# Two transformer blocks with conditioned norms on one core: second batch earlier in the prologue, projection in the next slot

## The chip, the core and the metric

The kernel runs on one core of one Trainium2 chip. The metric is the device time of one execution in microseconds (us); lower is better. Five engines run their own instruction queues in order and wait for one another through semaphores: TensorE (PE in the profile, its weight loads PEld), VectorE (DVE), ScalarE (ACT), GpSimd (POOL), and SyncE (SP), which only issues DMAs here.

## The reference

Two DiT blocks, one after the other, on x of shape (8, 128, 144), float32; 16 heads of width 9, hidden width 576. Each block, with its own weights:

```python
ada = silu(c) @ W_ada + b_ada
m0, m1, m2, m3, m4, m5 = split(ada, 6)
h = layernorm(x) * (1 + m1) + m0
q, k, v = split(h @ W_qkv + b_qkv, 3)        # 16 heads of 9
a = softmax(q k^T / 3) v
x = x + m2 * (a @ W_proj + b_proj)
h = layernorm(x) * (1 + m4) + m3
x = x + m5 * (gelu(h @ W_fc1 + b_fc1) @ W_fc2 + b_fc2)
```

## The kernel before

The 128 rows of a batch lie on the 128 partitions. `B` is 8 batches, `L` is 2 layers, `n` counts batches over both layers, `q` counts norms: within a layer norms 0 to 7 are the attention's and norms 8 to 15 the MLP's (norm 8 + b belongs to batch b). Matmuls that need more than one pass of accuracy split their operands into a high and a low part; hence `high_part` on ScalarE (L464), then `low_part` on GpSimd (L393 to L395), then `transpose_h` on TensorE (L878) and its eviction `evac_ht` (L470, for attention) or `evac_htm` (L526, for the MLP).

The attention of a layer is a software pipeline of slots `i` = 0 to 9 (`LAST`). In slot i, TensorE transposes the keys and queries of batch i + 1 (`transpose_k` L899, `transpose_q` L911), and runs two interleaved groups of score matmuls: `pair_x` (the scores from which the maximum of batch i is taken, second half, with the scores to exponentiate of batch i - 1, first half) and `pair_y` (second half of batch i - 1, first half of batch i + 1). VectorE takes the row maximum of each half (`neg_max` L721), which is put into the queries as two more columns (`split_max` L729, L730), so `pair_y` of slot i waits for the maximum of `pair_x`: both write the same bank S1. ScalarE exponentiates (`exp_half` L506). `values` (L999) multiplies by V. Between the pairs TensorE runs the qkv projection of batch i + 2 (`qkv` L889).

The output of batch b passes through a chain of steps in slot b + 2: `transpose_ot` (L1014, ahead of `pair_x`), `normalise` on VectorE (L738, L741), `transpose_o` (L1020, between the pairs), `evac_o` on ScalarE (L519), `project` (L1028, after `pair_y`), `gate` on VectorE (L748), `add_residual` on GpSimd (L399). In the next slots the second norm of that batch follows: `stats` on VectorE (L644, L645), which waits for the residual, `inv_std` on GpSimd (L376, L377), `scale_mlp` and `shift_mlp` on VectorE (L651, L661), `high_part`, `low_part`, `transpose_h`. Which norms a slot handles stands in `norms(i)`: i + 3 for i < 4, then 7 and 8 in slot 4, 9 in slot 5, 10 in slot 6, 11 in slot 7, 12 and 13 in slot 8, 14 in slot 9; the statistics are taken at the end of the slot before. From key batch 5 on, the keys are evicted by ScalarE (`evac_kt` L488) instead of VectorE (L715).

`keep_warm` (L872) multiplies a tile of zeros into a spare bank; it computes nothing. The prologue computes the conditioning for the first three batches with matmuls (`first_mods`), sends the rest through DRAM (`ada_columns`, `store_ada`, `load_mods`), and starts the first batches. `low_weights` on GpSimd (L350 to L361) computes the low parts of the next weights in pieces between the slots' work.

The order of the work is that of the code: each engine has a `slot(l, i)` function, and one function per step.

## Time and profile before

| | us |
|---|---|
| median of 3 runs | 178.86 |
| lowest, highest | 178.30, 179.44 |
| the profiled execution's own time | 178.4 |
| its span in the profile | 176.5 |
| granted TensorE clock in it | 0.998 of full speed |

The profile is of one execution; its span begins with the first instruction and ends with the last. In the timeline a row is start, duration, engine, line, operation, output<-input, shape, count, and in brackets the idle time of the engine just before it and what ended it. In the chain of work that ended last a row is start, the time for which the piece held the end, engine and line. Successive instructions of one engine overlap in part, so the step from one start to the next is often shorter than the duration.

### The profile page before, as it was taken

The numbers are of one execution on the slowest core, as the hardware profiler recorded it, in microseconds if no ns is written. First come the engines' busy times: TensorE is split into PE (matmuls) and PEld (weight loads), VectorE is DVE, ScalarE is ACT, GpSimd is POOL, SyncE is SP. The second block draws the span as 40 slices with busy tenths as digits, with TensorE's granted clock in tenths as the row PEclk, the third lists the DMA queues.
The fourth block names the chain that finished last, engine by engine and source line by source line (L and its number), as shares of the span: only waits on it lengthen the run. The fifth ranks groups of instructions, "written<-read, shape, count | busy, mean of one in ns | idle before, by whom it ended". The sixth has DMA issues, their size and how long they took to land.

```text
span 176.5 us, 5028 instructions
## 1 busy us (share of the span) xinstructions
PE 159.5 (90%) x1823; PEld 129.2 (73%) x1823; DVE 114.3 (65%) x307; ACT 117.6 (67%) x237; POOL 95.0 (54%) x259
## 2 busy tenths in 40 slices
PE   7998988999898999879897989999999999888993
PEld 6575876777786767668675878878787767677893
DVE  6669478896796765345165987977977775433222
ACT  3346578898798866673566656978899667664220
POOL 8469578668542758644777353566454425440000
PEclk9999999999999999999999999999999999999999
DMA  5939513134233200045000002330330000000111
GB/s 138 302 126 241 210 25 100 59 104 90 84 100 107 97 4 2 4 126 189 0 0 0 6 0 61 119 96 14 100 102 4 0 4 0 4 0 19 34 35 51
DMA packets 10134, 12.15 MB, mean 69 GB/s; under 512 B 878, under 2 KB 9718, under 8 KB 10110
## 3 DMA queue, kind: packets, MB, share of 16 engines
q1 hardware_dynamic: 9790, 11.76, 22.5%
q8 instruction: 15, 0.25, 0.6%
q10 hardware_dynamic: 320, 0.07, 0.2%
q14 instruction: 9, 0.07, 0.1%
HBM read 11.01 MB, written 0.81 MB: 67 GB/s over the span
## 4 chain that ended last, share of the span: by engine, by line
PE 60%; DVE 17%; POOL 8%; issue 7%; ACT 6%; POOLq 0%; DVEq 0%; ACTq 0%
DVE nm L721 9%; PE S L1045 8%; PE S L931 8%; PE bank L999 8%; PE bank L1063 8%; PE bank L1028 4%; PE bank L878 4%; PE bank L899 3%; ACT Pr L506 3%; PE S L872 3%; PE bank L983 3%; PE bank L889 3%; PE bank L911 2%; PE bank L1014 2%; POOL rstd L377 2%
## 5 line engine op out<-in xcount | busy, mean ns | idle before, releaser
L721 DVE TENSOR_REDUCE nm<-S 128x8 f32<-128x1024 f32 x32 | 38.8, 1218 | 2.8 <-PE S L922 2.3
L506 ACT ACTIVATE Pr<-S 128x1024 f32<-128x1024 f32 x32 | 32.8, 1026 | 3.5 <-PE S L931 3.2
L393 POOL TENSOR_TENSOR HS<-hf,HS 128x128 fp32r<-128x128 f32 x29 | 13.3, 459 | 35.2 <-ACT HS L464 35.1
L931 PE MATMUL S<-Q2T,KT 32*128 32x128 f32 x256 | 21.1, 282 | 4.1 <-DVE nm L721 3.0
L931 PEld LDWEIGHTS S<-Q2T,KT 32*128 32x128 f32 x256 | 16.9, 185 | 10.3 <-ACT Pr L506 7.0
L1063 PE MATMUL bank<-w,GE 128*128 128x144 f32 (+1 forms) x160 | 22.7, 289 | 1.0 <-DVE HS L686 0.9
L1045 PE MATMUL S<-HTM,w 128*128 128x512 f32 x80 | 23.0, 413 | 0.1
L1063 PEld LDWEIGHTS bank<-w,GE 128*128 128x128 f32 (+1 forms) x160 | 21.1, 190 | 2.2 <-ACT GE L536 1.4
L922 PE MATMUL S<-KT,Q1T 27*128 27x128 f32 x256 | 19.8, 283 | 0.5 <-DVE KT L715 0.5
L999 PE MATMUL bank<-Pr,V 128*32 128x128 f32 x512 | 18.3, 277 | 1.2 <-ACT Pr L506 1.0
L377 POOL TENSOR_TENSOR rstd<-veps,mhalf 128x1 f32<-128x1 f32 x32 | 17.8, 556 | 2.7
L889 PE MATMUL bank<-wq,HT 128*128 128x432 f32 x64 | 16.5, 379 | 0.4 <-ACT HT L470 0.2
L464 ACT CAST HS<-hf 128x144 fp32r<-128x144 f32 x32 | 10.1, 317 | 9.7 <-DVE hf L661 6.6
L878 PE MATMUL bank<-ident_r,HS 128*128 128x128 f32 x96 | 13.9, 254 | 2.9 <-POOL HS L395 1.5
L536 ACT ACTIVATE GE<-S 128x512 f32<-128x512 f32 (+1 forms) x20 | 11.2, 602 | 7.9 <-PE S L1045 7.9
L922 PEld LDWEIGHTS S<-KT,Q1T 27*128 27x128 f32 x256 | 15.6, 185 | 0.9 <-issue 0.6
L999 PEld LDWEIGHTS bank<-Pr,V 128*32 128x32 f32 x512 | 12.5, 109 | 4.7 <-ACT Pr L506 2.3
L1045 PEld LDWEIGHTS S<-HTM,w 128*128 128x128 f32 x80 | 13.8, 188 | 2.5 <-ACT GE L536 0.4
L376 POOL TENSOR_SCALAR veps<-mv 128x1 f32<-128x1 f32 x32 | 7.4, 230 | 14.4 <-DVE mv L645 12.4
L878 PEld LDWEIGHTS bank<-ident_r,HS 128*128 128x128 f32 x96 | 10.0, 140 | 5.4 <-issue 3.9
L479 ACT CAST QK<-bank 128x576 fp32r<-128x576 f32 x16 | 10.6, 661 | 4.6 <-PE bank L889 4.6
L754 DVE TENSOR_TENSOR tmp<-bank,MOD 128x144 f32<-128x144 f32 x16 | 4.9, 307 | 12.8 <-PE bank L1063 12.8
(103 smaller groups left out, 330.6 us busy)
## 6 DMA issues: line engine op xcount, KB each, us to landing
MOD<-ada_scratch SPq DMA_DIRECT2D x12, 432.0 KB, 3.7
MOD<-ada_scratch SPq DMA_DIRECT2D x2, 864.0 KB, 6.9
wada<-in_w_ada SPq DMA_DIRECT2D x4, 216.0 KB, 4.4
raw<-in_w_fc SPq DMA_DIRECT2D x2, 288.0 KB
w<-in_w_fc SPq DMA_DIRECT2D x2, 288.0 KB
out_x<-X SPq DMA_DIRECT2D x8, 72.0 KB, 1.6
raw_q<-in_w_qkv SPq DMA_DIRECT2D x2, 216.0 KB
X<-in_x SPq DMA_DIRECT2D x1, 360.0 KB, 5.4
```

Of the source, the lines that this page charges most:

```text
L377: nc.gpsimd.tensor_tensor(rstd[:, q % 2:q % 2 + 1], veps[:, q % 2:q % 2 + 1], mhalf[:], ALU.pow).then_inc(rstd_done, 1)
L393: nc.gpsimd.tensor_tensor(hs[:, LO_A:LO_A + P], h[:, 0:P], hs[:, 0:P].bitcast(F32), ALU.subtract)
L506: nc.scalar.activation(Pr[:, half * HALF:(half + 1) * HALF], S2[:], ACT.Exp, scale=SCALE).then_inc(exp_done[half], 1)
L536: nc.scalar.activation(GE[0:rows, g, m, :], fc1_bank[(MT * g + m) % 4][0:rows, :], ACT.Gelu_apprx_tanh).then_inc(gelu_done, 1)
L721: nc.vector.tensor_reduce(nm[:, n % 2, half * H // 2:(half + 1) * H // 2], s1_bank(b, half)[:].rearrange("p (h t) -> p h t", t=T), AX.X, A ...
L878: last = nc.tensor.transpose(b5[:, k * T:(k + 1) * T].bitcast(F32R), HS[:, q % 2, k * P:(k + 1) * P], ident_r[:])
L889: last = nc.tensor.matmul(b5[:, 0:3 * C], HT[:, h, :], wq[:, w, :], start=(k == 0), stop=(k == 3))
L922: last = nc.tensor.matmul(s1_bank(b, half)[:, k * BANK + g * T:k * BANK + (g + 1) * T], Q1T[r, n % 2, c], KT[r, n % 3, c], start=True, sto ...
L931: last = nc.tensor.matmul(S2[:, k * BANK + g * T:k * BANK + (g + 1) * T], KT[r, n % 3, c], Q2T[r, c], start=True, stop=True)
L999: last = nc.tensor.matmul(b7[HP * g:HP * (g + 1), half * T:(half + 1) * T], V[:, n % 4, HP * h - ODD * k:HP * (h + 1) - ODD * k], Pr[:, p ...
L1045: last = nc.tensor.matmul(fc1_bank[k % 4], w1[:, l, w, m * P:(m + 1) * P], HTM[:, g, h, :], start=(s == 0), stop=(s == 3))
L1063: last = nc.tensor.matmul(fc2_bank(l, b)[:, 0:C], GE[0:rows, g, m, c:c + T], w2[0:rows, m, :], start=(m == 0), stop=(m == MT - 1))
```

## The change

1. Prologue. The batch after the first is taken forward: its X is loaded earlier, `transpose_h(1)` writes a bank of its own, and its `qkv` runs ahead of the first scores instead of behind them. Its low part moves from GpSimd to VectorE, its key eviction from VectorE to ScalarE, and the clearing of `o` from VectorE to GpSimd. `keep_warm` is called with other counts.
2. Slots. `transpose_ot` and `project` move between the pairs, behind `qkv`. `project` of batch b = 0 to 4 runs in slot b + 3 instead of b + 2, and so do its `gate` and `add_residual`; `transpose_o` moves behind `values`; `evac_o` moves ahead of the first exponential. Batches 5 to 7 keep slot b + 2.
3. Second norm. In slots 6 and 7, `transpose_h` of norms 9 and 10 moves between the pairs, in place of one of two `keep_warm` matmuls there, and its eviction behind the first exponential. From slot 5 on, `scale_mlp` and `shift_mlp` come behind the second `neg_max` instead of ahead of `low_qk`, and `high_part` at the slot's end instead of ahead of the second exponential (in slot 7 just behind it).

The diff, cut to its core:

```diff
         def split_norms(i):
-            return (norms(i), []) if i == B else (norms(i)[0:1], norms(i)[1:])
+            return (norms(i), []) if i >= B else ([q for q in norms(i) if q < B], [q for q in norms(i) if q >= B])
...
 # GpSimd, slot
                 for q in norms(i):
                     low_part(q0 + q)
-                if 0 <= i - 2 < B:
+                if 0 <= i - 3 < B - 3:
+                    add_residual(n - 3, i - 3)
+                if i >= B - 1:
                     add_residual(n - 2, i - 2)
...
 # GpSimd, prologue
+            link(nc.gpsimd.memset(o[:], 0.0))
+            nc.gpsimd.memset(o[:, C:C + 1], 1.0)
...
-            low_part(1)
             inv_std(2)
...
 # ScalarE, slot
-                for q in transposes(i)[0:1]:
+                for q in transposes(i)[0:1] if not B - 2 <= i < B else []:
...
                     evac_q1(n0 + i + 1)
+                if 0 <= i - 3 < B - 3:
+                    evac_o(n0 + i - 3)
...
                     exp_half(n0 + i - 1, 0)
+                if B - 2 <= i < B:
+                    evac_htm(q0 + transposes(i)[0], n0 + transposes(i)[0] - B)
                 if 0 <= i + 2 < B:
                     split_qkv(n0 + i + 2)
-                if 0 <= i - 2 < B:
+                if i in (B, LAST):
                     evac_o(n0 + i - 2)
                 for q in split_norms(i)[0]:
                     high_part(q0 + q)
...
                     exp_half(n0 + i - 1, 1)
+                if i == B - 1:
+                    high_part(q0 + norms(i)[0])
                 if 0 <= i < B:
                     evac_q2(n0 + i)
+                if i == B - 1:
+                    evac_o(n0 + i - 2)
...
-                for q in split_norms(i)[1]:
+                for q in split_norms(i)[1] if i != B - 1 else []:
                     high_part(q0 + q)
...
 # VectorE, slot
-                if 0 <= i - 2 < B:
+                if i == LAST:
                     normalise(n - 2)
                 if 0 <= i < B and (l > 0 or i > 0):
                     neg_max(i, n, 1)
...
                     split_max(n)
+                if 0 <= i - 3 < B - 3:
+                    gate(n - 3, i - 3)
+                if 0 <= i - 2 < B - 1:
+                    normalise(n - 2)
...
                 for q in split_norms(i)[1]:
                     scale_mlp(q0 + q, l, q - B)
                     shift_mlp(q0 + q, l, q - B)
-                if 0 <= i - 2 < B:
+                if i >= B - 1:
                     gate(n - 2, i - 2)
                 for q in norms(i + 1) if i < LAST else [2 * B - 1]:
                     stats(l, q)
...
 # TensorE, slot
-                if 0 <= i - 2 < B:
-                    transpose_ot(l, i - 2, n - 2)
                 if 0 < i < B and (l > 0 or i > 1):
                     pair_x(i, n)
-                if i == B:
-                    fc1(l, 0, 0)
                 if i > 0 and 0 <= i + 2 < B:
                     qkv(l, i + 2, q0 + i + 2, n + 2)
                 if B - 2 <= i < B:
-                    pe.wait_ge(ht_evac, q0 + i + 4)
-                    keep_warm(b5, 2)
+                    pe.wait_ge(ht_evac, q0 + transposes(i)[0])
+                    transpose_h(q0 + transposes(i)[0])
                 if 0 <= i - 2 < B:
+                    transpose_ot(l, i - 2, n - 2)
+                if i == B:
+                    fc1(l, 0, 0)
+                if 0 <= i - 3 < B - 3:
+                    project(l, i - 3, n - 3)
+                if B - 2 <= i < B:
+                    pe.wait_ge(kt_evac, min(n + 2, n - i + B))
+                    keep_warm(b6, 1)
+                if i in (B, LAST):
                     transpose_o(n - 2)
...
                     for half in range(2):
                         values(i - 1, n - 1, half)
+                if 0 <= i - 2 < B - 3:
+                    transpose_o(n - 2)
+                if i == B - 1:
+                    project(l, i - 2, n - 2)
...
 # TensorE, prologue
             transpose_k(0, 0, 0)
             transpose_q(0, 0)
-            transpose_h(1)
+            pe.wait_ge(lo_done, 1)
+            qkv(0, 1, 1, 1)
             first_scores(0)
             pe.wait_ge(h_ready, 3)
-            keep_warm(b4, 1)
-            qkv(0, 1, 1, 1)
             ada_columns(1)
             keep_warm(b6, 3)
```

TensorE's queue in slot 4 of layer 0, before, from the end of `pair_x` (the rows of S<-Q2T,KT and S<-KT,Q1T are the pairs):

```order
L931 MATMUL S<-Q2T,KT 128x128 x2
L922 MATMUL S<-KT,Q1T 128x128 x2
L889 MATMUL bank<-wq,HT 128x432 x4
L1020 MATMUL bank<-consts,o 128x128 x2
L931 MATMUL S<-Q2T,KT 128x128 x2
```

and after the change, where `transpose_ot` (L1043) and `project` (L1059) stand there:

```order
L959 MATMUL S<-Q2T,KT 128x128 x2
L950 MATMUL S<-KT,Q1T 128x128 x2
L917 MATMUL bank<-wq,HT 128x432 x4
L1043 MATMUL bank<-consts,OT 128x4x32 x2
L1059 MATMUL bank<-wp,oT 128x144 x2
L959 MATMUL S<-Q2T,KT 128x128 x2
```

The projection has moved from behind `pair_y` to ahead of it, and is that of the batch before.

VectorE's queue in slot 5 of layer 0, before, from the second-half maximum to the next slot's (scale, shift, then `low_qk`, the first-half maximum, `gate`, `stats`, `normalise`):

```order
L721 TENSOR_REDUCE nm<-S 128x8
L729 CAST QK<-nm 128x4x4
L730 TENSOR_TENSOR QK<-nm,QK 128x4x4
L651 SCALAR_TENSOR_TENSOR h1m<-X,mv,MOD 128x144
L661 SCALAR_TENSOR_TENSOR hf<-h1m,rstd,MOD 128x144
L707 TENSOR_TENSOR QK<-bank,QK 128x32x9
L721 TENSOR_REDUCE nm<-S 128x8
L748 TENSOR_TENSOR tmp<-bank,MOD 128x144
L644 BN_STATS bst<-X 128x6
L645 BN_AGGR mv<-bst 128x2
L738 RECIPROCAL rs<-bank 128x16
L741 TENSOR_TENSOR o<-bank,rs 128x144
```

and after:

```order
L740 TENSOR_REDUCE nm<-S 128x8
L748 CAST QK<-nm 128x4x4
L749 TENSOR_TENSOR QK<-nm,QK 128x4x4
L769 TENSOR_TENSOR tmp<-bank,MOD 128x144
L759 RECIPROCAL rs<-bank 128x16
L762 TENSOR_TENSOR o<-bank,rs 128x144
L726 TENSOR_TENSOR QK<-bank,QK 128x32x9
L740 TENSOR_REDUCE nm<-S 128x8
L666 SCALAR_TENSOR_TENSOR h1m<-X,mv,MOD 128x144
L676 SCALAR_TENSOR_TENSOR hf<-h1m,rstd,MOD 128x144
L659 BN_STATS bst<-X 128x6
L660 BN_AGGR mv<-bst 128x2
```

Gate and normalise have moved ahead of the first-half maximum; scale and shift (h1m, hf) have moved behind it, right ahead of the statistics of the next norm.

ScalarE's queue in slot 5 of layer 0, before, from the first exponential to the next key eviction:

```order
L506 ACTIVATE Pr<-S 128x1024
L479 CAST QK<-bank 128x2x16x18
L481 COPY V<-bank 128x16x9
L519 COPY oT<-bank 128x256
L464 CAST HS<-hf 128x144
L506 ACTIVATE Pr<-S 128x1024
L500 CAST Q2T<-bank 128x512
L526 CAST HTM<-bank 128x3x128
L513 COPY OT<-bank 128x256
L488 CAST KT<-bank 128x512
```

and after:

```order
L512 ACTIVATE Pr<-S 128x1024
L485 CAST QK<-bank 128x2x16x18
L487 COPY V<-bank 128x16x9
L512 ACTIVATE Pr<-S 128x1024
L506 CAST Q2T<-bank 128x512
L532 CAST HTM<-bank 128x3x128
L519 COPY OT<-bank 128x256
L470 CAST HS<-hf 128x144
L494 CAST KT<-bank 128x512
```

The high part of the second norm (HS<-hf) has moved from ahead of the second exponential to the slot's end, behind the eviction of OT.

## Rows read from the trace of the kernel before

**Rows 1.** The page's first parts: engines' shares, and TensorE's granted clock.

```profile
PE 159.5 (90%) x1823; PEld 129.2 (73%) x1823; DVE 114.3 (65%) x307; ACT 117.6 (67%) x237; POOL 95.0 (54%) x259
...
PEclk9999999999999999999999999999999999999999
```

**Rows 2.** The chain that ended last, slots 3 to 4 of layer 1.

```profile
117.13 1.24 DVE nm L721
...
118.50 0.33 PE S L931 x2
...
119.63 0.56 PE bank L1028 x4
...
122.27 0.24 PE bank L1014 x2
...
123.19 1.24 DVE nm L721
```

**Rows 3.** The timeline of VectorE, layer 1, slots 5 to 7.

```profile
129.37 1.23 DVE L721 TENSOR_REDUCE nm<-S 128x8 f32<-128x1024 f32 x1
130.63 0.18 DVE L729 CAST QK<-nm 128x16 fp32r<-128x16 f32 x1
...
130.95 0.36 DVE L651 SCALAR_TENSOR_TENSOR h1m<-X,mv,MOD 128x144 f32<-128x144 f32 x1
131.35 0.37 DVE L661 SCALAR_TENSOR_TENSOR hf<-h1m,rstd,MOD 128x144 f32<-128x144 f32 x1
131.63 0.45 DVE L707 TENSOR_TENSOR QK<-bank,QK 128x288 fp32r<-128x288 f32 x1
132.00 1.22 DVE L721 TENSOR_REDUCE nm<-S 128x8 f32<-128x1024 f32 x1
133.13 0.30 DVE L748 TENSOR_TENSOR tmp<-bank,MOD 128x144 f32<-128x144 f32 x1
133.35 0.30 DVE L644 BATCH_NORM_STATS2 bst<-X 128x6 f32<-128x144 f32 x1
133.68 0.18 DVE L645 BATCH_NORM_AGGREGATE mv<-bst 128x2 f32<-128x6 f32 x1
135.03 0.26 DVE L738 RECIPROCAL rs<-bank 128x16 f32<-128x16 f32 x1 [1.17 <-PE bank L1014]
...
135.67 1.22 DVE L721 TENSOR_REDUCE nm<-S 128x8 f32<-128x1024 f32 x1
...
141.60 1.23 DVE L721 TENSOR_REDUCE nm<-S 128x8 f32<-128x1024 f32 x1
```

**Rows 4.** Timelines of ScalarE, GpSimd and VectorE: the second norm's hand-overs, layer 1, slot 7.

```profile
143.99 0.31 ACT L464 CAST HS<-hf 128x144 fp32r<-128x144 f32 x1 [1.14 <-DVE hf L661]
...
144.37 0.46 POOL L393 TENSOR_TENSOR HS<-hf,HS 128x128 fp32r<-128x128 f32 x1 [3.52 <-ACT HS L464]
...
145.11 0.49 POOL L399 TENSOR_TENSOR X<-X,tmp 128x144 f32<-128x144 f32 x1
...
145.63 0.31 DVE L644 BATCH_NORM_STATS2 bst<-X 128x6 f32<-128x144 f32 x1 [0.27 <-POOL X L399]
```

**Rows 5.** The chain that ended last, in the prologue behind the first scores.

```profile
14.70 0.43 PE bank L872
15.12 0.79 PE bank L889 x4
```

**Rows 6.** Timelines of GpSimd and ScalarE, layer 0, slots 3 and 4.

```profile
40.20 0.96 POOL L419 MEMSET GE<- 128x1024 f32 x1
...
45.01 0.31 ACT L464 CAST HS<-hf 128x144 fp32r<-128x144 f32 x1 [0.78 <-POOL hf L388]
```

**Rows 7.** The timeline of ScalarE, layer 1, slot 4: the eviction of o.

```profile
124.86 0.39 ACT L519 COPY oT<-bank 128x256 f32<-128x256 f32 x1
```

**Rows 8.** The chain that ended last, layer 1: the first pair of slot 8.

```profile
146.29 0.59 PE S L931 x7
```

**Rows 9.** The timeline of GpSimd, layer 0, slot 7: low parts of the next weights.

```profile
65.16 1.53 POOL L357 TENSOR_TENSOR wq<-raw_q,split_lo 128x128 fp32r<-128x128 f32 x4
```

More of the change, by code:

```diff
@@ L301, in _ @@
             load_qkv(0)
+            load(X[:, 1:FIRST_NORMS, :], x[1:FIRST_NORMS, :, :].rearrange("b t c -> t b c"), x_in[1])
             load_ada(0, 1)
-            for k, (b0, b1) in enumerate(((1, FIRST_NORMS), (FIRST_NORMS, B))):
-                load(X[:, b0:b1, :], x[b0:b1, :, :].rearrange("b t c -> t b c"), x_in[k + 1])
+            load(X[:, FIRST_NORMS:B, :], x[FIRST_NORMS:B, :, :].rearrange("b t c -> t b c"), x_in[2])
             sp.wait_ge(wada_cleared, 2)
@@ L833, in _ @@
             link(nc.vector.tensor_scalar(neg_low[:], low_row, -1.0, None, ALU.mult))
-            modulate_first(0)
+            scale_first(0)
+            shift_first(0)
+            dve.wait_ge(x_in[1], 16)
+            link(nc.vector.bn_stats(bst[:, 1, :], X[:, 1, :]))
             low_part(0)
-            stats(0, 1)
+            nc.vector.bn_aggr(mv[:, 1, :], bst[:, 1, :]).then_inc(stats_done, 1)
             low_weights_first()
-            modulate_first(1)
+            scale_first(1)
+            shift_first(1)
             stats(0, 2)
+            low_part(1)
             low_qk(0)
-            modulate_first(2)
+            scale_first(2)
             evac_kt(0)
-            link(nc.vector.memset(o[:], 0.0))
-            nc.vector.memset(o[:, C:C + 1], 1.0)
+            shift_first(2)
             stats(0, 3)
             neg_max(0, 0, 0)
+            low_qk(1)
             neg_max(0, 0, 1)
-            low_qk(1)
             split_max(0)
-            evac_kt(1)
             for l in range(L):
@@ L877, in transpose_h @@
                 for k in range(3):
-                    last = nc.tensor.transpose(b5[:, k * T:(k + 1) * T].bitcast(F32R),
+                    last = nc.tensor.transpose(ht_bank(q)[:, k * T:(k + 1) * T].bitcast(F32R),
                                                HS[:, q % 2, k * P:(k + 1) * P], ident_r[:])
@@ L1094, in slot @@
                     transpose_k(l, i + 1, n + 1)
-                for q in transposes(i)[0:1]:
+                for q in transposes(i)[0:1] if not B - 2 <= i < B else []:
                     if 1 <= q <= B:
@@ L1146, in slot @@
                         values(i - 1, n - 1, half)
+                if 0 <= i - 2 < B - 3:
+                    transpose_o(n - 2)
+                if i == B - 1:
+                    project(l, i - 2, n - 2)
             pe.wait_ge(warm_ready, 1)
-            spare = fc1_bank[3]
-            keep_warm(spare, 9)
+            spare = fc1_bank[2]
+            keep_warm(spare, 8)
             pe.wait_ge(silu_done, 1)
@@ L1153, in _ @@
             first_mods(1)
-            ada_columns(0)
-            keep_warm(spare, 1)
+            keep_warm(spare, 3)
             pe.wait_ge(ident_ready, 1)
             transpose_h(0)
-            keep_warm(spare, 2)
+            ada_columns(0)
             qkv(0, 0, 0, 0)
             first_mods(2)
+            transpose_h(1)
             keep_warm(spare, 2)
@@ L1174, in _ @@
             transpose_h(2)
-            pe.wait_ge(max_done[1], 1)
-            keep_warm(spare, 2)
+            pe.wait_ge(kt_evac, 2)
+            keep_warm(b6, 2)
             transpose_q2(0, 0)
```

24 lines of the change are left out of this document (17 added, 7 removed).

## The prediction

> **What bounds the kernel now.** I read the page's shares first. TensorE is busy 90% of the span at the full granted clock, no slice below it, and VectorE and ScalarE are busy about two thirds each [rows 1]. With shares that near to one another the order of the waits decides, so next comes the chain of work that ended last. In a steady slot it stays on TensorE but for one gap: from the start of the second-half maximum to the first matmul of the second pair, 118.50 - 117.13 = 1.37 us. TensorE fills that gap with qkv and two transposes; the rest of the slot (6.06 us from maximum to maximum) is TensorE alone [rows 2]. So work moved into the gap is worth something up to the gap's length, and what makes the maximum itself late costs in full.
>
> In slots 5 to 7 another ring closes, and the timelines show it. VectorE scales and shifts the second norm right behind the maximum, and ScalarE, waiting 1.14 us for it, makes the high part ahead of the second exponential [rows 3, 4]. The steps between slots are 6.30 and 5.93 us there [rows 3]. GpSimd waits up to 3.52 us for the high part and adds the residual only behind its low part; VectorE waits 0.27 us for that add in its statistics [rows 4]. That small wait is the place to watch.
>
> **The change part by part.**
>
> *Prologue.* Behind the first scores TensorE no longer runs a warming matmul (0.43 us) and the second batch's qkv (0.79 us) [rows 5]: 1.22 us at most. The transposes that follow still wait for `low_qk` of that batch, now between two maxima instead of behind both, so one maximum of 1.2 us or so goes out of their way. GpSimd's first low weights start later, because ScalarE now evicts the second batch's HT ahead of the high weights; `low_part(1)` leaves GpSimd. I take -0.8 us, between 0.4 and 1.2. The moved load of X is due earlier than before, `ada_columns(0)` behind one transpose delays the modulation loads by about that transpose and the qkv ahead of nothing; both are wanted only in the first slots, so I cost them at 0, and at 0.5 us if that cover is gone. Clearing `o` on GpSimd lies ahead of its first wait and costs nothing.
>
> *Slots 2 to 4.* `transpose_ot` (0.24) and `project` (0.56) leave the path; qkv, `transpose_ot` and `project` in the gap need 0.79 + 0.24 + 0.56 = 1.59 us against 1.37, so 0.22 sticks out; `transpose_o` comes behind `values`, which I price like `transpose_ot`, 0.24 [rows 2, 5]. Sum -0.80 + 0.22 + 0.24 = -0.34 a slot. ScalarE gives some of it back: `evac_o` (0.39 us) stands ahead of the first exponential, for which the second pair waits [rows 7], and with `project` gone the second half of `values` meets the second exponential still running. I take half, -0.17, for slots 3 and 4 (bounds 0 and -0.34), and -0.3 for slot 2, which only loses the transpose ahead of its pair. That is -0.65 in each layer. In layer 0 slot 4 also waited 0.78 us for GpSimd, which had cleared GE (0.96 us) behind a late residual [rows 6]. Now the residual there is of an earlier batch and done sooner; I take -0.25 of it here, and the rest below.
>
> *The new ring.* `add_residual` of batch i - 3 now runs in slot i, one slot later than before, and the statistics at the end of that slot need it. On GpSimd it stands behind the slot's `low_part`, that waits for the high part, this stands at the end of ScalarE's slot and needs scale and shift, and these have moved behind gate, normalise and the first-half maximum. VectorE's queue is in order, so its next second-half maximum waits behind the statistics. From maximum to maximum, by the steps between starts: maximum 1.26, split 0.32, gate 0.22, normalise 0.64, `low_qk` 0.37, first-half maximum 1.13, scale 0.40, shift 0.37 [rows 3]; hand-over 0.03, high part to low part 0.38, low part to add 0.74, add to statistics 0.52 [rows 4]; statistics 0.33 + 0.18 [rows 3]. Sum 6.89 us. From slot 5 to 6 that is +0.59 against 6.30; from 6 to 7, where `low_qk` falls away, 6.52 against 5.93, again +0.59. From slot 4 to 5 it is +0.71 against 129.37 - 123.19 = 6.18 in layer 1 [rows 2, 3]; in layer 0 that step had the 0.78 us of [rows 6] in it, so there I take +0.2. The stall that goes (the exponential behind the high part) is thus replaced by one on VectorE that is longer.
>
> *Slot 7 to 8.* Batch 5 keeps its slot, but its `project` now comes last, behind `evac_o`, which comes behind the high part of norm 11 and the eviction of Q2. From the maximum: 1.26 + 0.32 + 0.22 + 0.64 + 0.40 + 0.37 + 0.03 = 3.24 to the high part [rows 3, 4], 0.31 for it, 0.39 each for Q2 (priced like `evac_o`) and `evac_o` [rows 4, 7], `project` 0.56 and `transpose_h` 0.36 (priced by two transposes of 0.24, three being issued) [rows 2]: 5.25 us against 146.29 - 141.60 = 4.69 [rows 3, 8]. So +0.55 a layer, bounds 0 and 1.2.
>
> *Slot 8.* The residual of batch 5 came 1.18 us ahead of that pair [rows 4, 8]; now it comes behind it, and norm 13 waits for it. In layer 1 most of this was slack: +0.2. In layer 0 GpSimd has 1.53 us of low weights between that add and the next `inv_std` [rows 9], so the slack is used up: +1.0, bounds 0 and 1.4.
>
> One `keep_warm` matmul fewer in each of slots 6 and 7 saves nothing, since VectorE is waited for there; with the stall gone it would be some 0.2 us.
>
> *The sum.* Layer 0: -0.8 - 0.65 - 0.25 + 0.2 + 0.59 + 0.59 + 0.55 + 1.0 = +1.23. Layer 1: -0.65 + 0.71 + 0.59 + 0.59 + 0.55 + 0.2 = +1.99. Together +3.2 us. The profiled execution took 178.4 us (its span 176.5, with 1.9 around it) and the median of the runs is 178.86; from the one I get 181.6, from the other 182.1, and I say 181.9.
>
> **The rivals.** First, the new ring doesn't bind, because the residual's wait is short beside other slack, as its 0.27 us of before would have it. Then only the gains stand: -0.8 - 0.65 - 0.25 in layer 0, -0.65 in layer 1, and in both the second exponential no longer waits for the high part, at most 1.14 us in a slot [rows 4], of which ScalarE's own queue leaves perhaps 0.2 a layer. Sum -2.75 from 178.6, midway between the two times: 175.9 us. For it speaks that TensorE is the busiest engine [rows 1]; against it that each link of the ring is an in-order queue.
>
> Second, the lateness of layer 0 is absorbed where the layers meet, in work that waits for weights and the second half of the MLP. Then only layer 1's +2.0 is left, less a part of it at the end: 178.6 + 1.8 = 180.4 us, no change. The chain, on which the last batch's steps follow one another in both layers, speaks against it.
>
> Third, slower still. TensorE waits longer in slots 5 to 7, and the clock, at full speed in every slice now [rows 1], falls to the lower of its two levels there. A slot has 6.06 - 1.37 = 4.7 us of TensorE outside the gap [rows 2]; one such slot at half speed in each layer, half hidden by VectorE's wait, adds 4.7 us: 186.6. Against it: a slot's stall is near 1 us, and the transposes and warming matmuls lie in it. The Trainium skill, TensorE: Matmul & The Clock Gate, section "HAM oscillation — how this bites in real kernels", says that TensorE, idle between bursts, is set back to half clock and starts each burst slow. No run shown here has such a stretch.
>
> **How the numbers follow.** The forecast has 0.48, the first rival 0.22, the second 0.22, the third 0.08. A measurement of this kernel can tell about 1%, which is 177.1 to 180.6 us around the median: faster 0.22, within 0.22, slower 0.56. The range reaches from the middle of the first rival's case, 175.9, to 184.2, the forecast with the upper bounds of slots 7 and 8 (2 x 0.65 + 0.4 and some 0.6 of the prologue); what is left out is half of the first rival and the third.
>
> **What would show it.** VectorE's statistics in slots 4 to 6 should wait for GpSimd's residual by 0.4 to 1.7 us each, not 0.27; second-half maxima should stand 6.9 and 6.5 us apart in slots 5 to 7 and below 6 before; first scores should stand where they were and the first pair 0.8 us earlier. In layer 0 the second-half maximum of slot 4 should come 1.7 us earlier, and the last exponential of the layer about 1.2 us later than before. The forecast is wrong if the statistics find the residual done, or if the maxima are evenly below 6.1 us apart to slot 7.

## The result and the profile after

The changed kernel takes **182.05 us** (median of 4 runs, 181.09 to 182.31) beside 178.82 (178.3 to 179.44) for the kernel before on the same chip: ratio 1.0156, 95% interval 1.0117 to 1.0196. It is slower by 1.6%, as forecast, and the median is 0.15 us from the forecast. That it comes so near is luck: the runs below show that two errors cancelled in that sum.

The page of the profiled execution (182.06 us, span 180.3) answers [rows 1]; its fourth part gives the shares of the chain that ended last.

```profile
PE 160.4 (89%) x1817; PEld 130.0 (72%) x1817; DVE 112.4 (62%) x307; ACT 118.5 (66%) x238; POOL 93.8 (52%) x258
...
PEclk9999999999999999999998799999999999999999
...
PE 47%; DVE 23%; POOL 10%; issue 9%; ACT 7%; DMA 1%; DVEq 0%; POOLq 0%; ACTq 0%
```

In the kernel before the same line was

```profile
PE 60%; DVE 17%; POOL 8%; issue 7%; ACT 6%; POOLq 0%; DVEq 0%; ACTq 0%
```

Two things are new in this trace. The chain spends 23% of the span on VectorE instead of 17%, and 47% on TensorE instead of 60%, although no engine's share of busy time has grown; and two slices, the 22nd and 23rd of 40, lie below the full clock.

The chain itself, layer 0, slots 5 to 6, answers [rows 2]. Columns: start, duration, engine, tile and line.

```profile
47.12 0.32 DVE bst L659
47.57 1.22 DVE nm L740
50.22 1.22 DVE nm L740
51.74 0.38 DVE hf L676
52.15 0.33 ACT HS L470
52.55 0.46 POOL HS L396
53.32 0.46 POOL X L402
53.80 0.32 DVE bst L659
54.24 1.22 DVE nm L740
```

In a slot of [rows 2] the chain lay on TensorE but for the maximum. Here it has no TensorE step at all: maximum, first-half maximum, modulation, high part, low part, residual, statistics, next maximum. That is the ring of the prediction, link by link. The waits view shows two hand-overs of the ring (columns: engine, what waited, what for, us in total, times, longest). GpSimd's waits for the high part cost nothing by themselves, and they were as long before; VectorE's waits for the residual have grown, from 3.0 us to 13.5, of which 10.1 lie in six places of the ring:

```profile
POOL HS L396 <- ACT HS L470: 34.5, 25, 4.0
...
DVE bst L659 <- POOL X L402: 13.5, 11, 1.7
```

The timeline of VectorE in layer 1, slots 4 to 5, shows one of these six, with waits of 1.67 to 1.69 us (slots 4 to 6 of both layers); in [rows 4] such a wait took 0.27 us:

```profile
131.34 0.31 DVE L659 BATCH_NORM_STATS2 bst<-X 128x6 f32<-128x144 f32 x1 [1.68 <-POOL X L402]
131.68 0.18 DVE L660 BATCH_NORM_AGGREGATE mv<-bst 128x2 f32<-128x6 f32 x1
131.78 1.20 DVE L740 TENSOR_REDUCE nm<-S 128x8 f32<-128x1024 f32 x1
```

The steps from one second-half maximum to the next (start to start, from the timelines of VectorE; the row "first residual" is the first experiment below):

| layer, kernel | 1→2 | 2→3 | 3→4 | 4→5 | 5→6 | 6→7 |
|---|---|---|---|---|---|---|
| 0, before | 7.14 | 6.06 | 6.22 | 6.73 | 6.30 | 5.98 |
| 0, after | 6.89 | 5.72 | 5.90 | 7.01 | 6.67 | 6.30 |
| 0, first residual | 6.90 | 5.72 | 5.90 | 6.49 | 6.05 | 5.24 |
| 1, before | 6.78 | 6.07 | 6.06 | 6.18 | 6.30 | 5.93 |
| 1, after | 6.54 | 5.71 | 5.90 | 7.01 | 6.68 | 6.29 |
| 1, first residual | 6.55 | 5.71 | 5.92 | 6.24 | 6.10 | 4.98 |

Up to slot 4 the change wins 0.16 to 0.36 us a step; from there it loses 0.28 to 0.83.

**Where the 3.8 us went.** The spans differ by 180.3 - 176.5 = 3.8 us. The last exponential of layer 0 starts at 70.64 instead of 69.69 (+0.95), although the second-half maximum of slot 1 stands 0.72 earlier. The last one of layer 1 starts at 153.29 instead of 149.50 (+3.79), so behind it nothing more is lost. But between the layers something is: the second-half maximum of layer 1's slot 0 is late by the same 0.95 (97.61 instead of 96.66), that of slot 1 starts at 106.62 instead of 104.28, +2.34, and so 1.39 us went between the maxima of layer 1's slots 0 and 1, where the code on TensorE is the same. The windows of that place (columns: stretch, its length, busy us and instructions of PE, PEld, DVE, ACT and POOL, granted clock, DMA share and GB/s) show why:

```profile
96.00:97.00 1.00, 0.78 (x11) 0.74 (x11) 0.62 (x2) 0.33 (x1) 0.81 (x3) 1.00 0.00 0
97.00:98.00 1.00, 1.00 (x17) 0.91 (x18) 0.39 (x1) 0.64 (x2) 0.72 (x3) 0.78 0.00 0
98.00:99.00 1.00, 1.00 (x4) 0.93 (x3) 1.00 (x2) 0.00 (x0) 0.92 (x2) 0.50 0.04 8
...
100.00:101.00 1.00, 1.00 (x7) 1.00 (x6) 0.37 (x2) 0.98 (x3) 0.57 (x2) 0.51 0.00 0
101.00:102.00 1.00, 1.00 (x12) 0.78 (x11) 0.52 (x2) 0.86 (x2) 0.21 (x2) 1.00 0.00 0
```

and TensorE's timeline ahead of it:

```profile
94.93 0.54 PE L927 MATMUL bank<-ident_r,QK 128*128 128x128 f32 x4 [0.51 <-DVE QK L726]
...
96.22 0.42 PE L906 MATMUL bank<-ident_r,HS 128*128 128x128 f32 x3 [0.75 <-POOL HS L398]
...
97.50 1.78 PE L917 MATMUL bank<-wq,HT 128*128 128x432 f32 x4
99.09 2.32 PE L1094 MATMUL bank<-w,GE 128*128 128x144 f32 x10
```

For over 3 us the granted clock is 0.50, the lower of TensorE's two levels. The same two groups of matmuls, qkv and fc2, took 1.05 and 1.39 us before:

```profile
96.55 1.05 PE L889 MATMUL bank<-wq,HT 128*128 128x432 f32 x4
97.45 1.39 PE L1063 MATMUL bank<-w,GE 128*128 128x144 f32 x10
```

The waits of 0.51 and 0.75 us ahead of it stand in the trace of the kernel before as well, of the same length, and there the clock stayed at full speed. Of the four executions of the changed kernel three show a mean clock of 0.988 to 0.991 and took 182.0 to 182.3; the one at 0.998 took 181.09.

The kernel before is not free of such falls. Beside the experiments below it was run 40 times: 26 executions at a mean clock of 0.998 or more took 178.09 to 179.17 (median 178.50), and 14 at 0.990 took 179.33 to 180.21 (median 179.64), 1.1 us more. No trace shows where the clock fell in those 14. So the fall is not shown to come from the change; that it came in three of four executions here and in 14 of 40 there may be chance.

Between the two traces it is 0.95 + 1.39 + 1.45 = 3.79 us: layer 0's own loss, the clock where the layers meet, and layer 1's own loss from slot 1 to slot 8 (3.79 - 2.34).

### The profile page after: what moved, and what is told of

The parts are those of the page before. It is cut to its first block, busy times and chain, and to the rows that moved or that the text cites. A ratio compares the mean times of both kernels' runs of the same rounds, so it can differ in the third digit from the quotient of the medians.

```text
span 180.3 us, 5050 instructions
## 1 busy us (share of the span) xinstructions
PE 160.4 (89%) x1817; PEld 130.0 (72%) x1817; DVE 112.4 (62%) x307; ACT 118.5 (66%) x238; POOL 93.8 (52%) x258
## 4 chain that ended last, share of the span: by engine, by line
PE 47%; DVE 23%; POOL 10%; issue 9%; ACT 7%; DMA 1%; DVEq 0%; POOLq 0%; ACTq 0%
DVE nm L740 10%; PE bank L1094 9%; PE S L1076 7%; PE bank L917 5%; PE S L959 5%; PE bank L1027 4%; PE bank L906 3%; ACT Pr L512 3%; DVE hf L676 2%; PE bank L927 2%; POOL X L402 2%; PE bank L1059 2%; POOL HS L396 2%; PE bank L939 2%; ACT HS L470 2%
## 5 line engine op out<-in xcount | busy, mean ns | idle before, releaser
L396 POOL TENSOR_TENSOR HS<-hf,HS 128x128 fp32r<-128x128 f32 x28 | 12.8, 458 | 34.5 <-ACT HS L470 34.5
L1094 PE MATMUL bank<-w,GE 128*128 128x144 f32 (+1 forms) x160 | 23.6, 297 | 1.0 <-DVE HS L705 0.9
L1094 PEld LDWEIGHTS bank<-w,GE 128*128 128x128 f32 (+1 forms) x160 | 22.1, 198 | 2.2 <-ACT GE L542 1.3
L1027 PE MATMUL bank<-Pr,V 128*32 128x128 f32 x512 | 18.9, 277 | 2.6 <-ACT Pr L512 2.4
L906 PE MATMUL bank<-ident_r,HS 128*128 128x128 f32 x93 | 13.4, 253 | 5.4 <-POOL HS L398 3.0
L659 DVE BATCH_NORM_STATS2 bst<-X 128x6 f32<-128x144 f32 x31 | 9.5, 305 | 13.7 <-POOL X L402 13.5
L917 PE MATMUL bank<-wq,HT 128*128 128x432 f32 x64 | 17.4, 395 | 0.2 <-ACT HT L476 0.2
```

What stands on the lines that cost most here:

```text
L396: nc.gpsimd.tensor_tensor(hs[:, LO_A:LO_A + P], h[:, 0:P], hs[:, 0:P].bitcast(F32), ALU.subtract)
L906: last = nc.tensor.transpose(ht_bank(q)[:, k * T:(k + 1) * T].bitcast(F32R), HS[:, q % 2, k * P:(k + 1) * P], ident_r[:])
L917: last = nc.tensor.matmul(b5[:, 0:3 * C], HT[:, h, :], wq[:, w, :], start=(k == 0), stop=(k == 3))
L1027: last = nc.tensor.matmul(b7[HP * g:HP * (g + 1), half * T:(half + 1) * T], V[:, n % 4, HP * h - ODD * k:HP * (h + 1) - ODD * k], Pr[:, p ...
L1094: last = nc.tensor.matmul(fc2_bank(l, b)[:, 0:C], GE[0:rows, g, m, c:c + T], w2[0:rows, m, :], start=(m == 0), stop=(m == MT - 1))
```

## The experiments

Twelve kernels; each is the changed kernel (or the one named) with the edit shown. The kernel before was run beside them three times over, with medians of 178.71, 178.54 and 179.03 us; each ratio is to the runs beside it.

**The ring opened: the residual ahead of the low part.** On GpSimd, in each slot:

```diff
-                for q in norms(i):
-                    low_part(q0 + q)
                 if 0 <= i - 3 < B - 3:
                     add_residual(n - 3, i - 3)
+                for q in norms(i):
+                    low_part(q0 + q)
```

> The changed kernel with one thing turned round: on GpSimd, the delayed residual (batches 0 to 4) is added ahead of the slot's low part instead of behind it. If the ring over the residual is what makes slots 4 to 7 slow, VectorE's statistics no longer wait 1.68 us six times (0.3 us or less each), the second-half maxima of slots 4 to 7 stand 6.4 us or less apart instead of 7.01, 6.68 and 6.29, and the time falls by 2.5 to 5 us against the changed kernel, to 177 to 179.5 us. If the slots are slow for another reason (ScalarE's queue ahead of the first exponential, or the projection in the gap), the waits go but the maxima stay 6.7 to 7 us apart and the time stays above 181 us.

Measured: **177.0 us** (176.77 to 177.27), ratio 0.9903, interval 0.9865 to 0.9942: 5 us below the changed kernel, of which some 1 us is the clock, and below the kernel before. The timeline of VectorE, layer 0, slots 4 to 5:

```profile
45.17 0.30 DVE L659 BATCH_NORM_STATS2 bst<-X 128x6 f32<-128x144 f32 x1
45.51 0.18 DVE L660 BATCH_NORM_AGGREGATE mv<-bst 128x2 f32<-128x6 f32 x1
47.11 1.23 DVE L740 TENSOR_REDUCE nm<-S 128x8 f32<-128x1024 f32 x1 [1.42 <-PE S L950]
```

The statistics wait for nothing, and the maximum waits for TensorE's scores again. The two exchanged lines in GpSimd's queue take 0.5 to 1.3 us off each step of slots 4 to 7 (table). The clock did not fall in these runs.

**The prologue alone.** The kernel before with all edits to the prologue (and the second batch's bank), the slots as they were; of the diff the core on TensorE:

```diff
-            transpose_h(1)
+            pe.wait_ge(lo_done, 1)
+            qkv(0, 1, 1, 1)
             first_scores(0)
             pe.wait_ge(h_ready, 3)
-            keep_warm(b4, 1)
-            qkv(0, 1, 1, 1)
```

> The kernel before with the prologue part alone; slots as before. By the prediction it saves 0.8 us (0.4 to 1.2): first pair 0.7 us earlier and about 178 us, a ratio near 0.996. Rival: GpSimd's later start or the modulation loads take it back, and the second-half maximum of slot 4 in layer 0 comes as late as before, ratio 0.999 or more.

Measured: 177.67 us (177.26 to 178.91), ratio 0.9942, interval 0.9917 to 0.9967. The prologue wins 1.0 us of the median; the term was 0.8. Counting only executions at a clock of 0.995 or more, it is 0.84 (177.63 against 178.47).

**The slots alone.** The kernel before with all edits to the slots, the prologue as it was; of the diff the core on TensorE:

```diff
                 if B - 2 <= i < B:
-                    pe.wait_ge(ht_evac, q0 + i + 4)
-                    keep_warm(b5, 2)
+                    pe.wait_ge(ht_evac, q0 + transposes(i)[0])
+                    transpose_h(q0 + transposes(i)[0])
...
+                if 0 <= i - 3 < B - 3:
+                    project(l, i - 3, n - 3)
```

> The kernel before with the slots' part alone (projection one slot later, second norm moved); prologue as before. If the loss is all in the slots: 182.5 to 183 us, 0.7 above the changed kernel, with the same 1.7 us waits of the statistics. Rival, the two parts disturb one another: 181 us or less.

Measured: 182.33 us (181.46 to 183.44), ratio 1.0222, interval 1.0168 to 1.0276. That is just under the forecast of 182.5 to 183 and well above the rival's 181: all of the loss is in the slots. Its four executions ran at a clock of 1.0, 1.0, 0.991 and 0.989 and took 181.46, 181.83, 182.83 and 183.44: each fall of the clock goes with 1 us or more.

**The clock at the layer boundary.** Warming matmuls behind TensorE's two waits in layer 1's slot 0:

```diff
+                if l > 0 and i == 0:
+                    pe.wait_ge(kt_evac, n + 1)
+                    keep_warm(b6, 2)
                 if 0 <= i + 1 < B:
                     transpose_k(l, i + 1, n + 1)
...
+                    if l > 0 and i == 0:
+                        pe.wait_ge(q1_evac, n + 1)
+                        keep_warm(b7, 3)
```

> The changed kernel with two warming matmuls ahead of the key transposes and three ahead of the transposes of h in slot 0 of layer 1, where TensorE waits 0.5 and 0.75 us before its clock falls to half for 3.3 us in the profile. If the fall follows from these waits and costs 1.0 to 1.5 us, the granted clock is 0.995 or more in all runs and the median 181.0 to 181.2 us. Rival: the fall comes from something else, the runs still divide into about 181.1 and 182.1 us with clocks of 0.998 and 0.988, and the median stays near 182.

Measured: **181.09 us** (180.75 to 181.3), ratio 1.0129, interval 1.0097 to 1.0161, at a clock of 1.0 in each of six executions. The same place at full clock, in the windows view:

```profile
96.00:98.00 2.00, 2.00 (x27) 1.65 (x26) 1.00 (x3) 0.97 (x2) 1.55 (x5) 1.00 0.00 0
98.00:100.00 2.00, 2.00 (x17) 1.83 (x18) 1.98 (x2) 1.38 (x4) 1.27 (x3) 1.00 0.04 12
```

The step between the maxima of layer 1's slots 0 and 1 is 7.62 us again, as in the kernel before (9.01 in the changed kernel): the 1.39 us were the clock. So its fall is worth 1 us of the median. What the change costs without it is 2.4 us by the spans of the two traces (178.9 against 176.5), and 2.6 by the medians at full clock (181.09 against 178.47). This kernel, "warm" below, is the base of the next tests of the ring.

**A link of the ring made longer.** GpSimd does the first subtraction of the low part of norms 8 to 10 (slots 4, 5 and 6) once more, into a tile that nobody reads:

```diff
                 pool.wait_ge(hs_hi, q + 1)
+                if B <= q % (2 * B) < B + 3:
+                    k = 3 * (q // (2 * B)) + q % (2 * B) - B
+                    nc.gpsimd.tensor_tensor(unread[:, k, :], h[:, 0:P], hs[:, 0:P].bitcast(F32), ALU.subtract)
```

This is the warm kernel otherwise.

> The changed kernel with the warming matmuls of the layer boundary (181.1 us alone), and GpSimd does the first subtraction of the low part a second time, into a tile that nobody reads, in the norms of slots 4, 5 and 6 of both layers: 0.42 us more in a link of the ring, six times. Theory (the ring sets the steps from slot 4 to 7): each step grows by 0.40 to 0.45 us, to 7.4, 7.1 and 6.7, and the time by 2.2 to 2.8 us, to 183.3 to 183.9. Rival (TensorE or ScalarE sets the steps and the statistics' wait is cover): under 1 us in all, at most 182.0.

Measured: **184.37 us** (183.99 to 185.35), ratio 1.031, interval 1.0236 to 1.0385. VectorE's timeline in layer 0, slots 5 to 6:

```profile
48.31 1.20 DVE L744 TENSOR_REDUCE nm<-S 128x8 f32<-128x1024 f32 x1
...
54.97 0.31 DVE L663 BATCH_NORM_STATS2 bst<-X 128x6 f32<-128x144 f32 x1 [2.11 <-POOL X L406]
...
55.42 1.20 DVE L744 TENSOR_REDUCE nm<-S 128x8 f32<-128x1024 f32 x1
```

The steps of layer 0 are 7.42, 7.11 and 6.72 against 6.99, 6.68 and 6.30: +0.43, +0.43, +0.42 for an instruction that takes 0.41 us until the next starts (53.29 to 53.70 on GpSimd). Layer 1 has 7.45, 7.59 and 6.71; in the middle step the granted clock is 0.50 to 0.53 from 136 to 139 us, which no forecast held. The time came out 0.5 us above the theory's range; three of the four executions ran at a mean clock of 0.991, and the one at full clock took 183.99, 0.1 above it. That the ring sets these steps is shown.

**The high part early again.** In the warm kernel, `split_norms` as before and ScalarE's high part ahead of the second exponential in slot 7 too; projection, gate and residual stay one slot later:

```diff
-            return (norms(i), []) if i >= B else ([q for q in norms(i) if q < B], [q for q in norms(i) if q >= B])
+            return (norms(i), []) if i == B else (norms(i)[0:1], norms(i)[1:])
...
-                if i == B - 1:
-                    high_part(q0 + norms(i)[0])
```

> The changed kernel with the warming matmuls of the layer boundary (181.1 us alone), and the second norm's order undone: VectorE scales and shifts right behind the maximum and ScalarE makes the high part ahead of the second exponential, as in the kernel before; the projection, gate and residual stay one slot later. Theory (the ring needs both: the later residual and the low part behind a late high part): the low part comes early, the add behind it finds its data, the statistics of slots 4 to 6 wait under 0.4 us, the steps from slot 4 to 7 fall from 7.0, 6.7 and 6.3 to about 6.2, 6.3 and 5.9, so some 1.5 us a layer and 178.0 to 179.0 us in all. Rival (the residual one slot later is by itself what holds the statistics, since the projection ends last in its slot): the statistics go on waiting over 1 us and the time stays at 180.5 or above.

Measured: **184.10 us** (three executions, 184.06 to 185.24, at a mean clock of 0.972 to 0.991; a fourth took 189.52 at 0.945), ratio of the three 1.0312, interval 1.0257 to 1.0366. The theory's time is wrong, and of the rival the time came true but not its reason. The statistics' wait went in slots 5 and 6, to 0.18 to 0.54 us. In slot 4 it stayed at 1.68, because there the edit moves nothing: norm 8 is the slot's second norm and comes late in the kernel before too. Layer 0, slots 5 to 6:

```profile
52.34 0.31 DVE L657 BATCH_NORM_STATS2 bst<-X 128x6 f32<-128x144 f32 x1 [0.18 <-POOL X L402]
...
54.33 1.22 DVE L738 TENSOR_REDUCE nm<-S 128x8 f32<-128x1024 f32 x1 [1.46 <-PE S L948]
```

The steps are 6.99, 6.72 and 6.08 against 6.99, 6.68 and 6.30, so in slot 5 another wait took its place. TensorE's timeline in slot 5 of layer 1 names it: scale and shift now stand ahead of `low_qk` on VectorE, and the transposes of h wait for that, 0.98 us instead of 0.30.

```profile
134.69 0.45 PE L904 MATMUL bank<-ident_r,HS 128*128 128x128 f32 x3 [0.98 <-DVE QK L724]
135.06 1.61 PE L1025 MATMUL bank<-Pr,V 128*32 128x128 f32 x32
```

Behind this wait the clock fell, for ten us, as the windows of the same stretch begin to show. In layer 0 the same wait, 0.99 us, was followed by no fall.

```profile
135.00:136.00 1.00, 1.00 (x26) 0.78 (x28) 0.81 (x2) 1.00 (x3) 0.91 (x4) 0.77 0.00 0
136.00:137.00 1.00, 1.00 (x19) 0.60 (x7) 0.44 (x2) 0.65 (x3) 0.35 (x2) 0.50 0.06 16
```

It is at full speed again from 146 us. Layer 1's steps 5→6 and 6→7 are 8.18 and 7.46 against layer 0's 6.72 and 6.08: +2.84 us. The rest of the loss lies behind slot 7's maximum: from there to the last exponential it is 11.02 us in layer 0 (10.10 in the warm kernel) and 9.49 in layer 1 (8.55). There the second exponential stands behind a high part that waits 1.62 us for VectorE (layer 0). Taking out one cause of the ring is thus no proof against the ring, but with the projection in the gap the late second norm is not a mistake by itself: the early one costs more here.

**The maximum taken out of the ring.** In the warm kernel, on VectorE, scale and shift ahead of the next batch's first-half maximum, but behind `low_qk`:

```diff
+                for q in split_norms(i)[1]:
+                    scale_mlp(q0 + q, l, q - B)
+                    shift_mlp(q0 + q, l, q - B)
                 if 0 <= i and i + 1 < B and (l > 0 or i > 0):
                     neg_max(i + 1, n + 1, 0)
```

> The changed kernel with the warming matmuls of the layer boundary (181.1 us alone). On VectorE the second norm's scale and shift move one place forward, from behind the first-half maximum of the next batch to ahead of it, but stay behind low_qk; ScalarE's order and everything else stay. Theory (the ring's length is the sum of its links, among them that maximum): 1.13 us leave the ring, 7.0, 6.7 and 6.3 us become 5.9, 5.6 and 5.2, which is below what the rest of the slot needs (6.2, 6.1 and about 5.3 where the residual came first), so the steps fall to 6.0 to 6.4, 6.0 to 6.2 and 5.2 to 5.6 and the time to 177.3 to 178.8. Rival (ScalarE makes the high part at the end of its slot anyway, so scaling sooner only makes the first-half maximum late): the statistics go on waiting over 1 us and the time stays at 180.5 to 182.

Measured: 180.76 us (180.5 to 181.26), ratio 1.0087, interval 1.0057 to 1.0117: 0.3 us by the medians, 0.8 by the ratios, where the theory wanted some 3. The rival is right on the time. The modulation starts 1.1 us sooner behind the slot's maximum (51.01 - 47.96 = 3.05 against 51.74 - 47.57 = 4.17 in the changed kernel):

```profile
51.01 0.37 DVE L676 SCALAR_TENSOR_TENSOR hf<-h1m,rstd,MOD 128x144 f32<-128x144 f32 x1
...
54.20 0.31 DVE L659 BATCH_NORM_STATS2 bst<-X 128x6 f32<-128x144 f32 x1 [1.69 <-POOL X L402]
```

and yet the high part starts where it started, because ScalarE's queue has something ahead of it:

```profile
52.28 0.37 ACT L519 COPY OT<-bank 128x256 f32<-128x256 f32 x1 [0.38 <-PE bank L1027]
52.55 0.31 ACT L470 CAST HS<-hf 128x144 fp32r<-128x144 f32 x1
```

4.59 us from the maximum (52.55 - 47.96), against 52.15 - 47.57 = 4.58 in the changed kernel, where the same eviction of OT stands in front:

```profile
51.88 0.37 ACT L519 COPY OT<-bank 128x256 f32<-128x256 f32 x1 [0.39 <-PE bank L1027]
52.15 0.32 ACT L470 CAST HS<-hf 128x144 fp32r<-128x144 f32 x1
```

So the ring has **two arms of nearly one length** from the maximum to the high part. One is VectorE's, whose hf ends at 51.74 + 0.37 = 52.11. The other ends in the eviction of OT, behind which ScalarE makes the high part. The chain that ended last in this run shows by which way it comes in this step:

```profile
50.26 0.45 DVE QK L726
...
50.75 0.45 PE bank L906 x3
51.20 1.06 PE bank L1027 x32
```

It leaves VectorE behind `low_qk`, for which the transposes of h wait on TensorE, and goes by the values matmuls to OT; the second exponential had ended before, at 51.04 (50.01 + 1.03). (In the step 6→7, where there is no `low_qk`, it goes by the second pair and the values; in 4→5 of layer 0 by the modulation of norm 7 on GpSimd and the second exponential.) With the first arm shortened by 1.1 us the six steps shrink by 0 to 0.25 us, which is all by which the second arm is shorter. The links from the high part on are common to both, which is why the extra subtraction counted in full and the exchanged order on GpSimd opened the ring.

**Slot 8 of layer 0.** GpSimd's second part of the low weights (1.6 us) ahead of the low part in slot 7, where it waits anyway, instead of behind the late residual:

```diff
+                if i == B - 1 and l + 1 < L:
+                    low_weights(l + 1, 1, raw_q, wq, 3 * C, wq_hi, wq_ready)
                 for q in norms(i):
                     low_part(q0 + q)
...
-                if 6 <= i < 9 and l + 1 < L:
+                if i in (6, 8) and l + 1 < L:
```

Alone, in the warm kernel:

> The changed kernel with the warming matmuls of the layer boundary (181.1 us when looked at alone) and only the low weights of layer 0's slot 7 moved ahead of the low part on GpSimd. The ring of slots 4 to 7 is left as it is. Theory (slot 8 of layer 0 costs 1.0 us because the low weights stand between the late residual and the statistics' inv_std): the statistics still wait 1.7 us in slots 4 to 6, the maxima stand where they stood, the last exponential of layer 0 comes 0.8 to 1.5 us sooner, and the time is 179.9 to 180.3. Rival (the low weights fill time in which slot 8 waits for the residual of batch 5 itself, so that moving them frees nothing): 180.9 to 181.2.

Measured: 180.35 us (180.22 to 181.99), ratio 1.0112, interval 1.0053 to 1.0171. GpSimd's timeline in slots 7 and 8 of layer 0 was, in the changed kernel,

```profile
65.94 0.49 POOL L402 TENSOR_TENSOR X<-X,tmp 128x144 f32<-128x144 f32 x1 [0.69 <-DVE tmp L769]
66.38 1.60 POOL L360 TENSOR_TENSOR wq<-raw_q,split_lo 128x128 fp32r<-128x128 f32 x4
68.06 0.19 POOL L379 TENSOR_SCALAR veps<-mv 128x1 f32<-128x1 f32 x1
```

and is now

```profile
66.54 0.49 POOL L402 TENSOR_TENSOR X<-X,tmp 128x144 f32<-128x144 f32 x1 [0.69 <-DVE tmp L771]
67.22 0.19 POOL L379 TENSOR_SCALAR veps<-mv 128x1 f32<-128x1 f32 x1 [0.19 <-DVE mv L662]
```

The inverse deviation follows the residual after 0.68 us instead of 2.12. From slot 7's maximum to the last exponential of the layer there are 9.21 us instead of 10.10: -0.89, near the lower edge of the theory's 0.8 to 1.5. Of the time 0.74 us shows (181.09 to 180.35), which ends 0.05 us above the theory's range; the intervals of the two ratios overlap, so the trace is the better witness here.

**The edits that help, together.** Residual first and warm boundary:

> The changed kernel with both edits already looked at one by one: GpSimd adds the residual of batch i - 3 ahead of the slot's low part, and two and three warming matmuls lie behind TensorE's two waits in layer 1's slot 0. Theory (the ring costs some 5 us over both layers, the clock's fall at the layer boundary 1 us, and the two are separate): the order alone gave 177.0 us with the clock at full speed in its profile, so the warming matmuls find nothing left to mend in most executions and this one lands at 176.8 to 177.2. Rival (part of what the order won was the clock, which did not fall in its profile): the warming matmuls make no further difference in any run, and the spread over the runs is as wide as before, 176.8 to 178. Either way the maxima of slots 5 to 7 should stand where they stood with the order alone, below 6.3 us apart.

Measured: 176.96 us (176.64 to 177.53), ratio 0.9894, interval 0.9859 to 0.9929. The warming matmuls add nothing in the median, since the clock did not fall in the runs without them either; the two answers are not told apart. With the low weights sooner as well:

> The previous kernel, and in layer 0's slot 7 GpSimd makes the second part of the low weights (1.6 us, four instructions) ahead of the low part, where it waits anyway, instead of behind the last residual, where norms 12 and 13 of slot 8 wait for it. Theory (slot 8 of layer 0 is late by those low weights, the term of +1.0 in the prediction): rstd of norm 12 comes 1.0 to 1.6 us sooner, the last exponential of layer 0 some 0.8 to 1.3 us sooner, and the time is 0.6 to 1.2 us below that of the kernel before it, so near 176. Rival (the layer boundary absorbs it, since the first qkv of layer 1 waits for its weights): rstd and the exponential come sooner but the first maximum of layer 1 does not, and the time stays within 0.3 us.

Measured: **176.23 us** (175.98 to 176.49), ratio 0.9851, interval 0.9818 to 0.9884, the fastest of all, 2.3 us below the kernel before (178.54). The gain over the kernel without the last edit is 0.7 us, as the theory has it; the layer boundary does not absorb it. And with the maximum later on VectorE on top of that:

> The kernel with the residual first, the warming matmuls and the low weights sooner (176.2 us), with the scale and shift ahead of the first-half maximum as well. Theory (the statistics hardly wait there any more, so nothing of the ring is left to shorten, and the first-half maximum, for which the next first exponential waits, comes 0.77 us later): no gain, 176.0 to 177.2. Rival (what is left of the steps above 6 us is still the low part's lateness): 0.5 to 1.5 us less, 174.7 to 175.7.

Measured: 176.6 us (175.83 to 177.83), ratio 0.9866, interval 0.9797 to 0.9936: no gain, as the theory has it. Each of the four executions lies above the rival's range.

**The longer link in the open ring.** The same extra subtraction of the low part, now in the fastest kernel (176.23 us):

> The same second subtraction, in the kernel with the residual ahead of the low part, the warming matmuls and the low weights sooner (176.2 us). Theory (with the add ahead of the low part the ring is open and the low part has GpSimd's idle time to lie in): the steps from slot 4 to 7 stay within 0.1 us and the time within 0.4, 175.9 to 176.6. Rival (the low part still sets the steps through the transposes of h that wait for it): 2 us or so more, 178 to 179.

Measured: 177.36 us (176.98 to 177.48), ratio 0.9899, interval 0.9845 to 0.9953, against that kernel's ratio of 0.9851. Of the six steps five stay within 0.1 us, the last is 0.18 longer, so the ring is open; but the time is 0.9 us up by the ratios (1.1 by the medians), and both forecasts are missed. ScalarE's timeline in slot 7 of layer 0 says where: the eviction of the second norm's transposed h, without the extra subtraction

```profile
59.80 0.49 ACT L534 CAST HTM<-bank 128x384 fp32r<-128x384 f32 x1
```

and with it

```profile
60.27 0.48 ACT L538 CAST HTM<-bank 128x384 fp32r<-128x384 f32 x1 [0.21 <-PE bank L912]
```

From slot 7's maximum to the last exponential there are 9.73 us instead of 9.31. In layer 1 it is 9.43 instead of 9.00. The rival has this much right: in slot 7, where the change transposes h in TensorE's gap, a late low part is paid for, 0.4 us a layer.

## Why the prediction was right, and where it was wrong

**The mechanism is right and shown.** The ring stands in the chain link by link; the statistics wait 1.67 to 1.69 us in six places, at the upper end of the 0.4 to 1.7 forecast; 0.41 us more in one link lengthened each step of layer 0 by 0.42 to 0.43; two lines exchanged in one queue took it away. That the changed kernel is slower comes from there: what the ring cost (4.1 us, 181.09 to 177.0) is more than the 1.5 to 1.7 that the rest of the change wins (177.0 against 178.47 at full clock, 178.71 over all runs).

**The sum came out by two errors that cancel.** Forecast were +1.23 us in layer 0 and +1.99 in layer 1; measured +0.95 and +1.45, 2.4 together, which is also what the warm kernel's trace says. The missing part of the forecast 3.2 was made up by the clock at the layer boundary, 1.4 us in the profiled execution and 1 us in the medians, which no term held. Against the 14 executions of the kernel before in which the clock fell too (median 179.64) the changed kernel would be 2.4 us slower.

- *The term mis-sized: the ring's first stretch.* The steps of [rows 3] sum to 2.81 us from maximum to first-half maximum, with 0.64 for normalise; the chain shows 50.22 - 47.57 = 2.65. The statistics to the maximum took 54.24 - 53.80 = 0.44 instead of 0.51. So the steps are 6.67 and 6.30 and not 6.89 and 6.52: 0.22 too much, four times. From slot 4 to 5 the step is 7.01 in both layers, 0.12 over the sum of 6.89.
- *One arm of two.* The sum went along VectorE alone. That this was enough is luck: the arm over TensorE and the eviction of OT is as long within 0.25 us a step, and I had not added it up. Had it been longer, the sum would have missed it. The prediction counts the first-half maximum as a link of 1.13 us; moved alone it was worth 0.4 us in all six steps together.
- *Slots 2 to 4.* Forecast -0.65 a layer and -0.25 more in layer 0; the steps give -0.25 - 0.34 - 0.32 = -0.91 and -0.24 - 0.36 - 0.16 = -0.76. Slot 4's maximum in layer 0 came 1.63 us earlier, forecast 1.7. Right.
- *Prologue.* -0.8 forecast, -0.72 in the trace (slot 1's maximum), -0.84 to -1.0 by itself. The first scores stand at 13.9 instead of 14.0, as said.
- *Slots 7 and 8.* From slot 7's maximum to the last exponential +1.61 us in layer 0 (forecast 0.55 + 1.0) and +0.64 in layer 1 (0.55 + 0.2). From the maximum to the first pair of slot 8 in layer 1 it is 149.91 - 144.75 = 5.16, forecast 5.25. The low weights are worth 0.89 us of that in layer 0, forecast 1.0.

**The rivals.** The first, that the ring doesn't bind, falls with the chain. The second, that the layer boundary absorbs layer 0's lateness, falls too: the first maximum of layer 1 was late by the same 0.95 us (97.61 instead of 96.66), and what was won in slot 8 came through. The third named the right resource at the wrong place. In the traced execution the clock fell where the layers meet and not in slots 5 to 7, although a wait of 0.78 us in slot 7 of layer 1 is as long as those at the boundary; and it cost 1 us and not 4.7. The Trainium skill, TensorE: Matmul & The Clock Gate, section "HAM oscillation — how this bites in real kernels", has TensorE start a burst slowly after idling between bursts. The rows at 94.93 to 101 us agree in that the slow stretch follows waits; these are of 0.51 and 0.75 us, much shorter than the DMA waits of that section's case. In two of the experiments its place was right as well: ten us at the lower level behind a wait of 0.98 us in slot 5 of layer 1, for 2.84 us, with the high part early; and some 3 us at the same place behind waits of 0.87 and 0.30 us, for 0.5 us, with the longer link.

## What to carry to other kernels

When a producer moves one stage later, write down what stands ahead of it and of its consumer in each in-order queue, and close the circle: if it closes, its sum is the new period, and exchanging two instructions in one queue can be worth more than the move itself (here 4.1 us won, where the whole change cost 2.4). Add up every arm of such a ring, since a shorter arm wins nothing while another is as long. And compare kernels at equal granted clock before explaining a difference, over the executions of both: a stretch of unchanged code that got slower is the first place to look at the windows, and a fall that the kernel before has as well, in other executions, need not be the change's.

## What the runs showed of the hardware

The clock fell for over 3 us after two waits of 0.51 and 0.75 us in the profiled execution of the changed kernel (mean clock 0.988), and not in that of the kernel before, with waits of the same length at the same place. The mean clock varied between executions of one kernel: 0.988 to 0.998 in four of the changed kernel, 0.990 in 14 and 0.998 or more in 26 of the kernel before. A wait of 0.98 to 0.99 us in slot 5 was followed by a fall in layer 1 and by none in layer 0 of one and the same execution. So the length of a wait alone does not decide it, and what else does is open. Five extra matmuls in place of the two waits at the boundary kept the clock at 1.0 in six executions. The unchanged qkv and fc2 took 1.78 and 2.32 us at the lower level where they had taken 1.05 and 1.39.
